# Column quarters for the denominators, eight banks for the first projections, inverses spread by TensorE, and multiplications whose result is not used

## The diff under test

- Denominators: each head's 512 columns are split in two halves, and the four (head, half) products go to four groups of 32 PSUM partitions of `den`, with a one-hot matrix of 32 columns. `den_sb` has 256 columns, and the reciprocal is taken in it; the denominators no longer go through memory before it.
- Start: the ten first projections write to eight banks (`first_bank`) in place of one; the seven weight blocks are loaded into `att`, each with its own semaphore, where they shared two buffers of `w`; the stores of queries and keys each wait for their own part. TensorE no longer waits for the small loads before the main loop; VectorE still does. Six multiplications of a constant tile stand ahead of the first projection.
- End of attention: for the last sequence the inverses are picked (VectorE) and spread over the partitions by TensorE, and the output product adds a pair as soon as that pair is normalised, into four banks.
- Routing: 32 float32 multiplications of 256 columns stand between the counting and the lookup, 16 behind the lookup; nothing reads their results.

```diff
-INVERT_GAP, NORM_GAP, MOMENTS_GAP, CENTRE_GAP, RSTD_GAP = 3, 6, 24, 26, 25
+INVERT_GAP, NORM_GAP, MOMENTS_GAP, CENTRE_GAP, RSTD_GAP = 1, 6, 24, 26, 25
...
+        first_bank = [slot[0][:, 0, :], slot[0][:, 1, :], slot[1][:, 0, :], slot[1][:, 1, :], osum[0][:, :],
+                      osum[1][:, :], den[:, :], piece[:, :], osum[0][:, :], osum[1][:, :]]
+        spread_bank = [den, osum[0]]
+
+        def staged(n):
+            return att[:, 8 + n, :] if n < 3 else att[:, 2 * (n - 3):2 * (n - 3) + 2, :]
+
+        def out_bank(t):
+            return slot[t // 2][:, t % 2, 0:D]
...
             def send(b, m):
-                sp.wait_ge(piece_read, nth(b, "qk", 2 if m == 0 else 4) + 1)
...
-                for c in range(4):
-                    sp.dma_start(k_rows[b % 2, heads, c, :, :],
-                                 (kh, kl, kh, kl)[c][:, m, :].bitcast(F32)).then_inc(kq_sent, 16)
-                    sp.dma_start(q_rows[b % 2, heads, c, :, :],
-                                 (qh, ql, ql, qh)[c][:, m, :].bitcast(F32)).then_inc(kq_sent, 16)
...
+                sp.wait_ge(qk_hi, 5 * b + 3 * m + 1)
+                for c in (0, 3):
+                    sp.dma_start(q_rows[b % 2, heads, c, :, :], qh[:, m, :].bitcast(F32)).then_inc(kq_sent, 16)
+                low_made(3 * m)
+                for c in (1, 2):
+                    sp.dma_start(q_rows[b % 2, heads, c, :, :], ql[:, m, :].bitcast(F32)).then_inc(kq_sent, 16)
+                sp.wait_ge(qk_hi, 5 * b + (3, 5)[m])
+                for c in (0, 2):
+                    sp.dma_start(k_rows[b % 2, heads, c, :, :], kh[:, m, :].bitcast(F32)).then_inc(kq_sent, 16)
+                low_made((2, 4)[m])
+                for c in (1, 3):
+                    sp.dma_start(k_rows[b % 2, heads, c, :, :], kl[:, m, :].bitcast(F32)).then_inc(kq_sent, 16)
...
-            for n, (kind, c) in enumerate(CHUNKS):
-                if n >= 2:
-                    sp.wait_ge(w_split, 2 * (n - 1))
-                src = wqk_in[:, c, :] if kind == 0 else wv_in[:, c, :]
-                sp.dma_start(w[:, n % 2, 0, 0:src.shape[1]], src).then_inc(w_loaded[n % 2], 16)
+            for n in range(7):
+                src = wqk_in[:, n, :] if n < 3 else wv_in[:, n - 3, :]
+                sp.dma_start(staged(n), src).then_inc(w_loaded[n], 16)
             for m in range(2):
                 send(0, m)
                 gather(0, m)
+            load_rows(0)
             sp.dma_start(wo[:, :, :], wo_in).then_inc(small_loaded, 16)
...
                 act.wait_ge(den_full, PAIRS * (b + 1))
                 if b > 0:
-                    act.wait_ge(den_out, 32 * b)
-                act.activation(den_sb[:, :], den[:, :], ACT.Identity, bias=EPS_Z).then_inc(den_copied, 1)
+                    act.wait_ge(inv_out, 64 * b)
+                else:
+                    act.wait_ge(small_loaded, 64)
+                act.activation(den_sb[:, :], den[:, 0:QH], ACT.Identity, bias=EPS_Z).then_inc(den_copied, 1)
...
             def invert(b):
-                dve.wait_ge(den_in, 16 * (b + 1))
-                dve.reciprocal(den2[:, :], den2[:, :]).then_inc(inverted, 1)
+                dve.wait_ge(den_copied, b + 1)
+                dve.reciprocal(den_sb[:, :], den_sb[:, :]).then_inc(inverted, 1)
...
+            def pick(p):
+                if p == 0:
+                    dve.wait_ge(inverted, B)
+                    dve.wait_ge(paired, 1)
+                dve.tensor_scalar(inv[:, p // 2, QH * (p % 2):QH * (p % 2) + QH], den_sb[:, :], of_pair[:, p:p + 1],
+                                  None, ALU.mult).then_inc(picked, 1)
+
+            def normalise_last(p):
+                n = (B - 1) * PAIRS + p
+                dve.wait_ge(spread, p + 1)
+                dve.wait_ge(att_copied, n + 1)
+                dve.tensor_tensor(att[:, n % ATT, :], att[:, n % ATT, :], spread_bank[p % 2][:, :],
+                                  ALU.mult).then_inc(normalised, 1)
...
+            def spread_inverse(p):
+                pe.wait_ge(picked, p + 1)
...
+                for c in range(2):
+                    last = pe.matmul(spread_bank[p % 2][:, QH * c:QH * c + QH], of_group[:, c, :],
+                                     inv[:, p // 2, QH * (p % 2):QH * (p % 2) + QH], start=True, stop=True)
+                last.then_inc(spread, 1)
+
+            def output_last(p):
+                n = (B - 1) * PAIRS + p
+                pe.wait_ge(normalised, n + 1)
+                if p == 0:
+                    pe.wait_ge(squared, UNITS * PAIRS * B)
+                for t in range(NT):
+                    last = pe.matmul(out_bank(t), att[:, n % ATT, t * P:t * P + P], wo[:, p, :], start=(p == 0),
+                                     stop=(p == PAIRS - 1), skip_group_check=True)
+                    if p == PAIRS - 1:
+                        last.then_inc(out_full, 1)
...
                 for s in range(2):
-                    last = pe.matmul(den[HD * s:HD * s + HD, :], onehot[:, HD - 1 - p:2 * HD - 1 - p],
-                                     wsum[:, n % 2, s, :], start=(p == 0), stop=(p == PAIRS - 1),
-                                     skip_group_check=True)
+                    for c in range(2):
+                        at = 32 * (2 * s + c)
+                        last = pe.matmul(den[at:at + 32, 0:QH], onehot[:, 31 - p:63 - p],
+                                         wsum[:, n % 2, s, QH * c:QH * c + QH], start=(p == 0),
+                                         stop=(p == PAIRS - 1), tile_position=(0, at), skip_group_check=True)
                 last.then_inc(den_full, 1)
 
+            pe.wait_ge(idle_made, 1)
+            for _ in range(6):
+                pe.matmul(piece[:, 0:2 * P], idle_in[:, 0:P], idle_in[:, :], start=True, stop=True)
...
-            pe.wait_ge(small_loaded, 16 * (3 + D // zrow.shape[1]))
...
-            for t in range(NT):
-                output(B - 1, t)
+            spread_inverse(0)
+            for p in range(PAIRS):
+                if p + 1 < PAIRS:
+                    spread_inverse(p + 1)
+                output_last(p)
...
         pe.matmul(totals[:, :], ones[:, :], flat, start=True, stop=True).then_inc(counted, 1)
+        idle = logits[:, :, :].rearrange("p t e -> p (t e)")
+        for _ in range(32):
+            pe.matmul(idle_out[:, :], count128[:, :], idle, start=True, stop=True)
         for t in range(TT):
...
         last.then_inc(found_all, 1)
+        for _ in range(16):
+            pe.matmul(idle_out[:, :], count128[:, :], idle, start=True, stop=True)
```

More of the change, by code:

```diff
@@ L44 @@
 XH_GAP, XL_GAP = 7, 8
-INVERT_GAP, NORM_GAP, MOMENTS_GAP, CENTRE_GAP, RSTD_GAP = 3, 6, 24, 26, 25
+INVERT_GAP, NORM_GAP, MOMENTS_GAP, CENTRE_GAP, RSTD_GAP = 1, 6, 24, 26, 25
 COPY_UNIT, DEN_UNIT = 3, 2
+QH = N // 2
 def piece_numbers():
-    order = [(0, "qk", i) for i in range(5)] + [(0, "v", t) for t in range(NT + 1)]
+    order = []
     for b in range(B):
@@ L65, in piece_numbers @@
                 order.append((b - 1, "router", 0))
-    order += [(B - 1, "out", t) for t in range(NT)] + [(B - 1, "turn", k) for k in range(2)] + [(B - 1, "router", 0)]
+    order += [(B - 1, "turn", k) for k in range(2)] + [(B - 1, "router", 0)]
     return {key: n for n, key in enumerate(order)}
@@ L129, in attention @@
         mask = sb("mask", [P, 2 * P])
-        onehot = sb("onehot", [P, 2 * HD - 1])
+        idle_in = sb("idle_in", [P, 2 * P])
+        onehot = sb("onehot", [P, 63])
+        of_pair = sb("of_pair", [P, PAIRS])
+        of_group = sb("of_group", [P, 2, P])
         stats = sb("stats", [P, NT, 6])
@@ L140, in attention @@
         piece = ps("piece", [P, N])
-        w_loaded = [sem("w_loaded0"), sem("w_loaded1")]
+        w_loaded = [sem(f"w_loaded{i}") for i in range(7)]
         small_loaded = sem("small_loaded")
         w_split = sem("w_split")
+        idle_made = sem("idle_made")
         consts, zeroed, filled, router_made = sem("consts"), sem("zeroed"), sem("filled"), sem("router_tables")
@@ L220, in store_inverse @@
                         sp.wait_ge(inv_loaded[i], 32 * b * PAIRS // (2 * len(inv_loaded)))
-                sp.dma_start(inv_rows.rearrange("h (c n) -> (h c) n", n=H * N // P), den2[:, :]).then_inc(inv_out, 16)
-                sp.wait_ge(inv_out, 16 * (b + 1))
+                for s in range(2):
+                    for c in range(2):
+                        at = 32 * (2 * s + c)
+                        sp.dma_start(inv_rows[PAIRS * s:PAIRS * s + PAIRS, QH * c:QH * c + QH],
+                                     den_sb[at:at + PAIRS, :]).then_inc(inv_out, 16)
             def load_inverse(b, g):
@@ L251, in _ @@
             sp.wait_ge(zeroed, 1)
[L252 to L255, removed]
+            sp.dma_start(ybuf[0:1, :], zrow).then_inc(small_loaded, 16)
             for b in range(B):
@@ L276, in _ @@
                     load_rows(b)
[L277 to L280, removed]
             store_rows(B - 1)
@@ L366, in high_qk @@
             def high_qk(b, i):
```

(114 more changed lines are left out.)

56 lines of the change are left out of this document (32 added, 24 removed).

## The computation

```python
# phi(q).phi(k) = 1 + s/4 + s*s/32, with s = q.k over 16 features
A_qk  = jnp.tril(einsum(phi(q), phi(k)))            # 512 x 512 per head
A_qk2 = einsum(phi(q), phi(k_enc))                  # 512 x 128 per head, keys of the first 128 tokens
z   = 1.0 / ((phi(q) * (phi(k_enc).sum + cumsum(phi(k)))).sum(-1) + EPS)   # the denominators
out = (A_qk @ v + A_qk2 @ v_enc) * z                # per head, 64 wide
x   = layernorm(x + out @ Wout.T)
logits = x @ wr + br                                # top 1 of 8 experts, gate from the top 2
x   = layernorm(x + gate * (gelu(x @ w1[e] + b1[e]) @ w2[e] + b2[e]))
```

## Where the time went without the edit

| what | us |
|---|---|
| time, median of 3 runs | 1259.55 (1258.03 to 1260.37) |
| profiled execution: its own time, and the span of its profile | 1259.57, 1257.8 |
| TensorE busy over the span | 1092.6 (87%) |
| VectorE, GpSimd, ScalarE busy | 681.5, 592.1, 428.2 |
| stretch 20 to 80: TensorE busy, granted clock 0.63, 0.80, 0.60 in its three thirds | 30.99 of 60 |
| stretch 200 to 340, inside the attention: TensorE, VectorE, GpSimd busy, clock 0.98 | 134.53, 85.21, 74.85 of 140 |
| stretch 820 to 860: TensorE busy, clock 0.59 and 0.65 | 20.37 of 40 |
| stretch 860 to 900: TensorE busy, clock 0.64 | 15.85 of 40 |
| stretch 900 to 1257, mostly experts: TensorE busy, clock 0.94 | 323.40 of 357 |
| last output product of the attention read by VectorE | at 867.47 |
| reciprocal of 128 x 64 on VectorE after the last sequence | 0.55 |
| first product `up` of the experts, 8 records at 915.34 | 5.46 |

### One profiled run, no edit

One profiled execution on the slowest core, in us unless ns is written; L12 is line 12 of the kernel. 1 busy time (PEld: TensorE's weight loads), 2 busy tenths in 40 slices (PEclk: granted clock), 3 DMA queues, 4 the chain that ended last, 5 costly groups with the idle time before them and its releaser, 6 DMA issues. The chain is left out here.

```text
span 1257.8 us, 16168 instructions
## 1 busy us (share of the span) xinstructions
PE 1092.6 (87%) x5008; PEld 632.5 (50%) x5009; DVE 681.5 (54%) x1033; ACT 428.2 (34%) x804; POOL 592.1 (47%) x568
## 2 busy tenths in 40 slices
PE   2479999999998998998998998937269999999994
PEld 2234445545544544544544544415237776666663
DVE  4238685576577478468468468532613333333332
ACT  1235543443353353344343344300022333333331
POOL 0147764564566465555456466610013444444442
PEclk7779998999999999999998999957589999999997
DMA  3633444344333344343434424030590010011010
GB/s 108 218 112 114 170 144 168 111 139 137 140 103 125 133 140 143 117 163 113 147 134 114 174 86 132 1 103 17 221 372 26 29 33 31 30 33 31 28 32 0
DMA packets 56865, 137.52 MB, mean 109 GB/s; under 512 B 8197, under 2 KB 12294, under 8 KB 54504
## 3 DMA queue, kind: packets, MB, share of 16 engines
q1 hardware_dynamic: 53064, 127.47, 30.0%
q0 software_dynamic: 3744, 9.31, 2.4%
HBM read 90.09 MB, written 47.58 MB: 109 GB/s over the span
## 5 line engine op out<-in xcount | busy, mean ns | idle before, releaser
L359 ACT ACTIVATE w<-slot 128x1024 f32<-128x1024 f32 (+1 forms) x256 | 235.0, 919 | 222.5 <-PE slot L606 222.0
L319 POOL TENSOR_TENSOR wsum<-w 128x1024 f32<-128x1024 f32 x64 | 162.5, 2539 | 270.3 <-DVE w L450 270.3
L622 PE MATMUL osum<-w,values 128*64 128x512 f32 (+3 forms) x1280 | 253.9, 492 | 15.4 <-ACT att L378 13.9
L447 DVE SCALAR_TENSOR_TENSOR w<-w,mask 128x256 f32<-128x256 f32 (+1 forms) x192 | 204.0, 1062 | 112.6 <-ACT w L359 111.7
L450 DVE TENSOR_SCALAR w<-w 128x1024 f32<-128x1024 f32 (+3 forms) x256 | 182.8, 718 | 54.9 <-ACT w L359 54.9
L578 PE MATMUL piece<-wo,att 128*128 128x256 f32 x512 | 131.5, 414 | 27.8 <-DVE att L459 18.1
L322 POOL TENSOR_TENSOR wsum<-wsum,w 128x768 f32<-128x768 f32 x64 | 118.5, 1851 | 64.6 <-DVE w L450 64.2
L1082 PE MATMUL down<-w,active 128*128 x624 | 144.9, 386 | 2.6 <-ACT active L1028 2.4
L1094 PE MATMUL up<-w,rowsT 128*128 x312 | 142.3, 599 | 0.7 <-ACT rowsT L1017 0.7
L606 PE MATMUL slot<-qop,kop 64*128 64x512 f32 (+3 forms) x640 | 126.3, 425 | 17.9 <-DMA attention_rows<-den 14.1
L1028 ACT ACTIVATE active<-upT,b 128x128 f32<-128x128 f32 x312 | 84.7, 382 | 157.5 <-PE upT L1106 157.5
(11 more groups left out here) (134 smaller groups left out, 1093.3 us busy)
## 6 DMA issues: line engine op xcount, KB each, us to landing
kop<-k_rows SPq DMA_DIRECT2D x32, 640.0 KB, 4.5
qop<-q_rows SPq DMA_DIRECT2D x32, 512.0 KB, 5.6
inv<-inv_rows SPq DMA_DIRECT2D x64, 256.0 KB, 4.0
w<-in_w SPq DMA_DIRECT2D x16, 1024.0 KB, 9.2
k_rows<-kh SPq DMA_DIRECT2D x32, 320.0 KB
k_rows<-kl SPq DMA_DIRECT2D x32, 320.0 KB
q_rows<-qh SPq DMA_DIRECT2D x32, 256.0 KB
q_rows<-ql SPq DMA_DIRECT2D x32, 256.0 KB
```

The costliest lines, as they stand in the source:

```text
L319: pool.tensor_tensor(dst, src[:, :, 0:N], src[:, :, N:2 * N], ALU.add).then_inc(wsummed, 1)
L359: act.activation(w[:, n % 2, :, at:at + cols], slot[u % 2][:, :, 0:cols], ACT.Square, bias=HALF_ROOT).then_inc(squared, 1)
L447: dve.scalar_tensor_tensor(src[:, :, 0:cut], src[:, :, 0:cut], 0.5, mask[:, 0:cut].unsqueeze(1).to_broadcast([P, 2, cut]), ALU.add, ALU.mu ...
L622: last = pe.matmul(osum[n % 2][HD * s:HD * s + HD, q0:N], values[:, j, h * HD:h * HD + HD], w[:, n % 2, s, at:at + N - q0], start=(u == 0) ...
```

## Measured

The kernel now needs 3.2% less time.

The changed kernel takes 1219.02 us (1217.95 to 1222.14, 4 runs) against 1259.96 us before: ratio 0.9681, interval 0.9659 to 0.9703, 40.9 us less. The forecast was 1204 us.

A forecast was written before the change was run, and what follows sets the result against it. TensorE was taken to bound the kernel until attention ends near 829 us, with latency bounding the start, end of attention and routing. Gains of 20 + 21 + 10 + 4 = 55 us took 1259.5 to about 1204 us, range 1187 to 1224.

The forecast's parts named there:

- Start: Before the first scores: a bank per projection and weights loaded at once start the stores 12 to 15 us earlier; 21 us.
- Denominators: Denominator products in each pair: quarters of 256 columns run side by side, saving 0.45 us for 64 pairs; 20 us counted.
- Waits for other engines: Inside the attention: where GpSimd's sums or VectorE's low parts end the wait, the denominators' gain is lost, two or three pairs of eight.
- End of attention: After the last denominators: without the inverses' way through memory, first output near 833 and outputs done to about 857; 10 us.
- Routing: Between counting and experts: 32 idle multiplications fit the 14.88 us wait, lookup and first expert product then run faster; 4 us.
- The rival: Denominators: the four quarters do not overlap, eight records take 1.8 us instead of 0.96, giving 1278 us; slower: chance 0.03.

## Review

### Why the prediction was right in its direction and 15 us too low

The main cause of the measured gain is the new start. Put alone on the old kernel, it takes 1230.94 us against 1258.17, 27.2 us of the 40.9. Which part of the new start brings how much was not tried. Where the rest lies is read from the two traces.

- **Start, forecast 21 us, measured 27.2.** The mechanism was right: a single bank made each first projection wait for VectorE (12.58 us in one wait), the stores and gathers came after it, and TensorE then waited 14.07 us for loads that it did not need. The term was too small. The stores were to start 12 to 15 us earlier; they start 20.1 us earlier (11.13 against 31.24), and the first scores with them (32.52 against 52.87). The wait for the small loads, which VectorE keeps (10.10 us), costs TensorE only 3.96 us, since it has a pair's work at hand.
- **Denominators, forecast 20 us, measured 2.7** (1255.44 against 1258.17 with the quarters alone). This is the step that failed. That the quarters run side by side was right: eight records in 0.64 us. The 20 us were 29 us of multiplication time, at 0.45 us for each of 64 pairs, less 9 us lost in waits. Two things were wrong. The first is the size. The next work starts 0.57 us behind the start of the group instead of 0.96, and the group itself starts 0.1 us later behind the products before it. So a pair saves 0.29 us, and 64 pairs 18.6 us, 10 less than counted. The second is that the time was counted at a fixed clock. Over seven sequences with quarters TensorE was busy for 9.1 us less (630.59 against 639.69), where 0.29 us a pair would give 16.2: the lower clock took some 7 us. In the whole changed kernel a sequence takes 99.06 us at a granted clock of 0.95, where one before took 99.20 at 0.98. The clearest case had VectorE's normalisation cut to one column. There a sequence at full clock took 92.67 us with quarters and 93.84 without, but the later ones took 95.51 and 93.80. With quarters the clock fell to 1.2 GHz, among other places behind the router's narrow multiplications, and the products there took 1.97 us instead of 1.08. Whether it fell there for the shorter records or for a wait that grew from 0.25 to 0.54 us before them is not shown.
- **Waits for other engines, forecast to take the gain in two or three pairs of eight, 9 us.** The size was about right, though it came off a smaller saving: with the quarters alone TensorE was idle for 8.2 us more over the seven sequences (48.19 against 39.96). But less waiting did not bring the gain back: with the normalisation cut, the kernel took 1227.57 us with quarters and 1225.04 without. Nor did the clock alone: idle multiplications that brought it back to 0.98 left a sequence at 98.71 us, while the wait for the low part of the keys grew from 1.36 to 2.38 us. How the loss divides between the two in the full kernel stays open beyond these estimates, as a kernel that holds the clock at no cost was not tried.
- **End of attention, forecast 10 us, by the traces 14.5** (51.5 us from the last copy of denominators to the last logits before, 37.0 after). The mechanism was right, the size too small. A pair of spreading and output takes 2.59 us at full clock, not 2.8 with part at half clock, and the first two spreadings are done before the first output, so that the outputs end 25.3 us behind the copy, where 29 were forecast. No run had this part alone.
- **Routing, forecast 4 us faster, measured 5.2 slower.** The 32 multiplications ahead of the lookup did as forecast: they fill the wait, and the lookup takes 4.87 us instead of 7.08. The first product of the experts, which was also to run faster, takes 6.55 us instead of 5.46. The 16 multiplications behind the lookup were not priced. They last 8.81 us and keep TensorE in the stage until 866.6, while VectorE is through at 859.6, and the next stage starts when all engines are out of this one. Without them the way from the last denominators to the end is 6.7 us shorter (413.4 against 420.1) and the routing itself 1.4 us faster than before (34.8 against 36.2), though the medians, 1215.53 and 1219.02, are only 3.5 us apart. Nor does their work reach the experts: the first product, behind a wait of 8 to 10 us for the gathered rows, takes 6.46 us without them.
- **The rival,** quarters that do not overlap, fell: their records do.

So it is in part luck that the time lies in the range of 1187 to 1224. The errors had both signs: 6 and 4.5 us too little for start and end, 17 and 9 too much for denominators and routing.

### What to carry to other kernels

At the start of a kernel, count every wait that a single PSUM bank or a broad semaphore makes, and give it banks that are idle anyway: here a start rebuilt in this way, with loads and stores that wait for less, brought two thirds of the gain. Price a shortened multiplication from start to start, the step into it as well as the step out of it: here that made 0.29 us of 0.45. Before it is priced at full clock, look at what follows it: if that is narrow work or a wait, compare the granted clock of the stretch before and after. Idle multiplications belong only where TensorE is not the last engine to leave the stage.

### What was not expected of the hardware

- The granted clock fell where the trace shows TensorE busy throughout. Its last wait, 0.55 us, ended at 310.22, it was busy 4.00 of 4.00 us from 311 to 315, with `den` and the router's 8-column products as the last work, and had 0.53 of the clock from 315.10 to 318.50. The Trainium skill, TensorE: Matmul & The Clock Gate, What's actually happening, says that the clock gate goes by how busy TensorE has been recently; here the busy time of the trace does not foretell the clock, and the measurement decides. With four records of 512 columns for `den` ahead of the same router, the clock stayed at 1.00 in the kernel before (345.70 to 349.00), and behind five of its six routers the products took 1.08 us; behind the sixth they took 1.98.
- Eight records of 256 columns on four tiles of 32 columns take 0.64 us in all, though each record lasts 0.39 us (median).
